# Output projection of the grouped attention on two column halves of TensorE

### Which function is being tuned?

```python
x = x + _L3_xattn_ref(_layernorm(x), ctx, ...)     # the change lies in its last product
x = x + _L3_ffn_ref(_layernorm(x), ...)            # the expert layer that follows it

# inside _L3_xattn_ref
probs = jax.nn.softmax(scores, axis=-1)
out = jnp.einsum('bhlm,bmhd->blhd', probs, v_full)
out = out.reshape(B, L, NUM_HEADS * HEAD_DIM)      # 56 rows x (16 heads x 128)
return out @ wo                                    # 2048 x 256
```

### Which lines change?

Heads 0 to 7 are summed in PSUM rows 0 to 55 and heads 8 to 15 in rows 64 to 119 of the same bank; their products are issued in turns, head h and then head h + 8. VectorE adds two partial sums to `x` instead of one, the second addition waiting for the first.

```diff
-    ps = core.ps[0:S, 0, 0:D]
+    sides = [core.ps[p:p + S, 0, 0:D] for p in (0, SIDE)]
+    half = HG // 2
 
     @stage.tensor
     def _(pe):
         pe.wait_ge(wo_loaded, 16)
-        for h in range(HG):
-            last = pe.matmul(ps, core.qT[:, h, :], core.wo[:, h, :], start=(h == 0), stop=(h == HG - 1))
+        for h in range(half):
+            for i, ps in enumerate(sides):
+                last = pe.matmul(ps, core.qT[:, i * half + h, :], core.wo[:, i * half + h, :], start=(h == 0), stop=(h == half - 1))
         last.then_inc(sig["gp_made"].sem, 1)
 
     @stage.vector
     def _(dve):
         dve.wait_ge(sig["gp_made"].sem, 1)
-        dve.tensor_tensor(core.x[:, :], ps, core.x[:, :], ALU.add).then_inc(sig["gp_added"].sem, 1)
+        core.dve.link(dve, dve.tensor_tensor(core.x[:, :], sides[1], core.x[:, :], ALU.add))
+        dve.tensor_tensor(core.x[:, :], sides[0], core.x[:, :], ALU.add).then_inc(sig["gp_added"].sem, 1)
     core.x_ready = sig["gp_added"], 1
     return stage
```

### What does the profiler show before the change?

The page is one execution under the profiler, slowest core; times in us unless marked ns, Lnnn a source line. Parts: engine busy times, 40 slices in busy tenths (PEclk is TensorE's granted clock), DMA queues, the critical chain, the costliest instruction groups (busy, mean ns, idle before and its releaser), DMA issues. The chain is left out here.

```text
span 589.7 us, 9720 instructions; the slowest of 8 cores (580.5 to 589.7 us)
## 1 busy us (share of the span) xinstructions
PE 487.8 (83%) x3473; PEld 342.2 (58%) x3473; DVE 422.4 (72%) x845; ACT 279.5 (47%) x492; POOL 190.2 (32%) x113
## 2 busy tenths in 40 slices
PE   2996899899989988277993899998699766999788
PEld 1664667556656756114772566778377513788644
DVE  4688788867788978686992688996386655887043
ACT  2225353334334443207894488997345473444112
POOL 1334444223545654269910045000242352000000
PEclk9999899899999999665997899998699996899979
DMA  8995556999539999467498825001710202960000
GB/s 217 241 316 163 153 147 159 311 274 281 158 111 207 259 257 269 134 184 218 133 213 204 206 78 175 5 3 50 258 27 0 73 0 81 299 248 1 2 0 5
DMA packets 69147, 90.21 MB, mean 153 GB/s; under 512 B 8013, under 2 KB 56555, under 8 KB 68843
## 3 DMA queue, kind: packets, MB, share of 16 engines
q1 hardware_dynamic: 68885, 89.46, 54.6%
q10 hardware_dynamic: 214, 0.12, 0.1%
HBM read 72.62 MB, written 16.96 MB: 152 GB/s over the span
## 5 line engine op out<-in xcount | busy, mean ns | idle before, releaser
L1133 PE MATMUL kv_ps<-kv_wp,kv_cp 128*125 128x512 f32 x576 | 154.5, 415 | 14.2 <-DVE kv_cp L971 11.2
L1133 PEld LDWEIGHTS kv_ps<-kv_wp,kv_cp 128*125 128x125 f32 x576 | 105.9, 192 | 43.8 <-issue 16.0
L1445 DVE CUSTOM_DVE_ANT_0 qa_t<-qa_ps,key_scale 128x1024 f32<-128x1024 f32 x84 | 98.3, 1193 | 19.8 <-issue 16.8
L1531 ACT ACTIVATE qa_r<-qa_t,qa_bias,q_scale 128x2048 f16<-128x2048 f32 (+1 forms) x42 | 85.9, 2046 | 0.2
L1032 POOL TENSOR_TENSOR kv_cp<-kv_ct,kv_cp 128x1000 fp32r<-128x1000 f32 x23 | 53.7, 2336 | 95.4 <-ACT kv_cp L1061 95.4
L989 DVE TENSOR_TENSOR kv_kv<-kv_ps,kv_bias 125x512 f32<-125x512 f32 x96 | 64.0, 675 | 20.8 <-PE kv_ps L1133 11.3
L1341 PE MATMUL qa_ps<-key_int,q_block 128*128 128x512 bf16 (+1 forms) x192 | 56.9, 428 | 15.9 <-DMA key_int<-key_int_dram 11.8
L1353 PEld LDWEIGHTS qa_pt<-qa_ident_h,qa_r 128*128 128x128 f16 (+1 forms) x658 | 44.2, 103 | 34.5 <-ACT qa_r L1531 17.5
L1353 PE MATMUL qa_pt<-qa_ident_h,qa_r 128*128 128x128 f16 (+1 forms) x658 | 54.0, 228 | 10.1 <-ACT qa_r L1531 8.7
L1313 POOL TENSOR_TENSOR qa_vh<-place,wp 128x1024 f16<-128x1024 f32 (+1 forms) x18 | 40.3, 2278 | 62.0 <-PE qa_pv_ps L1370 50.2
L1040 POOL TENSOR_TENSOR kv_k<-kv_kv,kv_rs 125x1024 f16<-125x1024 f32 x24 | 46.5, 1939 | 31.8 <-DVE kv_rs L1012 31.6
(11 more groups left out here) (345 smaller groups left out, 804.5 us busy)
## 6 DMA issues: line engine op xcount, KB each, us to landing
kv_ct<-in_ctxT SPq DMA_DIRECT2D x24, 500.0 KB, 7.7
place<-v_dram SPq DMA_DIRECT2D x22, 512.0 KB, 5.3
v_dram<-kv_kv SPq DMA_DIRECT2D x24, 448.0 KB
key_scale<-in_L1w SPq DMA_DIRECT2D x4, 1536.0 KB, 13.4
key_scale<-scales_dram SPq DMA_DIRECT2D x24, 250.0 KB, 5.4
key_scale<-scales_dram SPq DMA_DIRECT2D x22, 256.0 KB, 5.6
place<-in_L1w SPq DMA_DIRECT2D x2, 1536.0 KB, 16.2
place<-in_L3w SPq DMA_DIRECT2D x2, 1536.0 KB, 17.4
```

Of the source, the lines that this page charges most:

```text
L1133: last = pe.matmul(self.ps[0:CH, m % KV_BANKS, :], self.cp[:, q % 2, x, k, c * CH:(c + 1) * CH], self.wp[:, y, k, :], start=((k, x, y) == ...
L1445: dve.tensor_tensor_reduce(out=t[:, piece % TSLOTS, at:at + m], in0=ps[:, n % 2, 0:m], in1=core.key_scale[0:TR, u * UNIT:u * UNIT + m], sc ...
L1531: act.activation(r[:, piece % RSLOTS, 0:m], t[:, piece % TSLOTS, 0:m], ACT.Exp, bias=bias[:, i % 2:i % 2 + 1], scale=core.q_scale[:, i:i + ...
```

### What were the times without the change?

| | before |
|---|---|
| median of 3 runs | 590.17 us (587.09 to 591.38) |
| profiled execution, its own time | 591.49 us |
| its span on the slowest core (core 1) | 589.7 us |
| spans of all cores | 580.5 to 589.7 us |
| TensorE busy on core 1 | 487.8 us (83%) |
| mean granted clock, core 1 / core 7 | 0.918 / 0.936 |

### Did it help?

The kernel needs nearly the same time, 0.45% less.

| | before | after |
|---|---|---|
| median of 20 runs | 588.33 us | 586.47 us |
| ratio of the runs, 95% interval | | 0.9955 (0.9936 to 0.9974) |
| spans of the 8 cores in the profile | 580.5 to 589.7 us | 576.1 to 582.9 us |
| TensorE busy, slowest core | 487.8 us | 482.7 us |

The ratio is 0.45% off 588.3 us, 2.6 us, with an interval from 1.5 to 3.8 us; it leaves out the slow runs, in which the cores of one die are granted a lower clock and which the medians include. The medians lie 1.9 us apart, also inside that interval. The predicted step was 2.9 us.

A forecast was written before the change was run, and what follows sets the result against it. TensorE alone was taken to bound every core in the output projection. The projection loses 3.4 us and the second addition gives 0.45 us back, -2.9 us in sum: 590.2 becomes 587.3 us, between 585.0 and 590.0.

The forecast's parts named there:

- The predicted step: Whole kernel: projection 3.4 us less, second addition 0.45 us back, together 2.9 us less, half a per cent.
- The projection bounds the stretch, alone: Output projection: TensorE alone bounds every core while other engines wait, so whatever it gains or loses is on the path.
- A pair costs what one pass did, so the projection loses 3.4 us: Output projection: sixteen pairs at 0.215 us take 3.4 us where core 7 took 6.8 us, 3.4 us less.
- The second addition gives 0.45 us back: After the projection: the addition linked behind the first costs 0.42 us plus a few hundredths for hand-over, 0.45 us.
- The low clock costs the same before and after: Projection on core 1: low stretch unchanged in length, about 5.4 us remain of 8.8 us, again 3.4 us less.
- The rival: Expert layer stays at half clock to its end: 11.6 us double, giving 598.9 us; slower by over 1% had 0.04.
- the layer open at half clock: Expert layer: granted clock 0.50 from 573 to 575 us, then full clock from 577 to 587 us.

### Why was the prediction right?

**The main cause.** Passes that write PSUM rows 0 to 55 and passes that write rows 64 to 119 run side by side on TensorE when they stand near each other in the program. The sixteen heads of the output projection took 7.08 us of TensorE time at full clock before and 3.67 us after. In a kernel that kept the order of heads and both sums but put the two sums on the same rows 0 to 55, in two banks, the passes again started over 6.7 us and the time was that of the kernel before (ratio 1.0001, 0.9963 to 1.0039). With both halves used in one bank, but all heads of one placed ahead of all heads of the other, only four passes of each half overlapped and the time was again that of the kernel before (ratio 0.999, 0.9949 to 1.0031). So the cause is the column half, not the shorter sums and not the change of accumulator. The Trainium skill, "TensorEngine Tiling (Array Packing)", section "Key Properties", says that different tiles can load weights and multiply in parallel; the traces here agree, with a pair started every 216 ns where a single pass took as much.

**The time.** The forecast was 587.3 us, between 585.0 and 590.0, and the median of 20 runs was 586.47 us. It had been counted from 590.2 us, a median of three runs; 20 runs put the kernel before at 588.33 us, from where the same step ends at 585.4 us. So it is partly chance that the forecast time lies as near as 0.8 us. The test is the step, 2.9 us forecast and 2.6 us measured (1.5 to 3.8 us), and the pieces below.

**The projection bounds the stretch, alone.** Right. From the barrier that closes the grouped attention to the norm's power on GpSimd a core spent 8.57 us at full clock before and 5.61 us after; nothing but TensorE, the additions and the statistics lies in it. On 20 runs the ratio is 0.9955 (0.9936 to 0.9974), which is 2.6 us, and the 2.96 us of this stretch lie within the interval. The runs are thus in accord with all of it reaching the end, but do not resolve a few tenths of a us.

**A pair costs what one pass did, so the projection loses 3.4 us.** Right to a hundredth: 7.08 - 3.67 = 3.41 us. The price had been taken from the expert layer, whose products already alternated between the halves, eight passes of them in 0.86 us at full clock. In both, each product is two passes on one half, so the passes that run together are not neighbours in the program. The shape was nearly the same (256 columns, float32), which is likely why it carried over. With the projection computed eight times over, in the kernel before and in the changed one, a round cost 6.91 us with one half and 3.45 us with two.

**The second addition gives 0.45 us back.** Right: with both sums on the same rows, where TensorE's work is as before, the stretch was 9.02 us instead of 8.57 us.

**The low clock costs the same before and after.** Right. On some cores TensorE ran at half clock for a while in the projection. That cost 10.26 - 8.57 = 1.69 us before and 7.30 - 5.61 = 1.69 us after, and the granted clock was 0.50 (1.2 GHz) for 3.4 us of the projection either way; on a core with it the 32 passes took 5.35 us, where 5.4 us were forecast. Five cores had such a stretch in the profile before and six after, so the profiles do not show that the change sets who has one.

**The clock could have turned it round.** The rival was that less work on TensorE keeps the expert layer at half clock, at worst to its end. It did not happen: from the norm's transposes to the end that layer took 18.15 to 19.35 us on the eight cores before and 18.15 to 19.15 us after, and on no core did half clock last beyond its first 7.1 us. Where a core stands in this range follows from how much half clock falls into the layer: 18.14 to 18.17 us with none, 18.16 to 18.32 us with 3.4 us, 19.03 to 19.35 us with 6 to 6.8 us, on the eight cores of each kernel measured here. The forecast had the layer open at half clock, as it read on core 1. That held for six of eight cores before and for four after; two cores of each ran it wholly at full clock. The rival also priced half clock as doubling what it covers. In the opening it does not: 6.8 us of it cost 1.2 us, where doubling would cost 3.4 us. TensorE is not alone there; at full clock it was busy 4.5 of the first 6.1 us and VectorE 4.6. The 11.6 us that the rival put on the rest of the layer stay untested, as no core had half clock there. What decides whether a core's clock falls before or in this layer was not settled: behind the changed kernel's projection eight times over, three of eight cores had 6.1 to 6.3 us of it there and took 19.04 us; behind that of the kernel before eight times over, none had more than 3.4 us.

**How small the gain is against the profile's own scatter.** The two profiled executions differ by 6.8 us, but 3.6 us of this arose before the projection, where the programs are the same. Read from the spans alone the change would have looked more than twice as large as it is. The stretch between the barrier and the norm, equal to 0.01 us on all cores with the same clock in it, gives its size.

### What carries over to other kernels?

Here a float32 product with 56 output rows, on PSUM rows 0 to 55, left room on TensorE for a second one on rows 64 to 119. Splitting the contraction into two sums on these rows, with their products alternating, halved its time, at the price of one more addition (0.45 us for 56 x 256). By these numbers, an estimate for this shape, it pays where TensorE works alone on the path and the product takes longer than about twice that addition. Price it from a place in the same kernel that already works in two halves, and look at starts per microsecond, since the recorded length of a pass and the busy share over the product do not change.

### What did the runs show of the hardware that was not expected?

With all passes of one half placed ahead of all passes of the other, four pairs still overlapped at the switch: the passes took 28 steps of 216 ns instead of 32, and the stretch was 8.21 us instead of 9.02 us. So TensorE reached about four passes ahead to one for the other column half (inferred from the number of pairs, as the records do not name the heads). The changed kernel needs such a reach as well: a head is two passes on the same half, and passes on one half never started less than 215 ns apart at full clock, yet in the changed kernel the second pass to start came 6 or 7 ns after the first on every core. The overlap depends on the distance in the program, and heads in turns get all of it.
